# Attention and expert kernel rewritten: plain fp32 products, 64-row transposes, units of 1024 scores, layer 1 begun on half the tokens

## The diff under test

All four compute engines now follow tables of named tasks (`xT0@01` is a task and the PSUM banks that it fills; `S.6`, `T.6`, `PV.6` are a unit's scores, transposes and outputs). Layer 0 has two units of four pairs of heads for the first query tile and four units of two pairs for the second, layer 1 has eight units of two heads; each has 1024 scores a partition in two banks. Every transpose is made as two of 64 rows, into two banks. Projections are one plain fp32 product, so the splits are gone. GpSimd normalizes a whole bank with one tensor_tensor. Layer 1's k, q and v of the first token tile are placed before and between the last outputs of layer 0 and the second tile's layer norm. Its values go through DRAM instead of TensorE, its keys are copied to the other partition half by DMA. The experts' first weights (We1) are loaded after the layer-1 weights with no wait. There are 18 warm-up products instead of 10.

```diff
-WARM_START = 10
+N_PROB, N_TURNED, N_SIN = 5, 3, 4
+WARM_START = 18
+A_UNITS, B_UNITS, C_UNITS = range(0, 2), range(2, 6), range(6, 14)
+PE_ORDER = """
+    xT0@01 Q.0@2 K.0@3 K.2@4 S.2@56 Q.3@7 K.3@1 Q.2@0 thr@2 Q.1@3 S.1@46 K.1@7 V.0.1@5 S.0@10 T.2@23 S.5@74 V.0.0@5 V.1.0@6 S.3@32
+    T.1@15 PV.2@6 V.1.1@0 PV.1@5 T.0@12 S.4@03 PV.0@5 T.3@21 out0.0@4 T.5@75 PV.3@0 T.4@62 xT1.0@31 PV.5@4 q.0.1@5 k.0.0@7 PV.4@0
+    k.0.1@6 out0.1@2 v.0.0@3 q.0.0@1 tk.0@45 xT1.1@07 v.0.1@6 q.1.1@2 q.1.0@3 tq.0@70 k.1.0@1 logit@4 k.1.1@5 v.1.1@6 tq.1@20 S.6@73
+    S.8@14 v.1.0@6 tk.1@52 place@0 S.7@76 S.9@52 xe@3 dT@01 hid.1@7 T.6@30 S.11@15 S.10@23 PV.6@0 T.9@64 hid.0@1 T.8@24 S.13@06 T.7@34
+    PV.8@2 PV.9@3 PV.7@4 hT@17 S.12@36 T.10@45 eo@1 PV.10@7 out1.0@2 T.12@45 T.11@63 T.13@10 PV.12@7 PV.11@5 PV.13@4 comb@3 out1.1@6
+"""
...
-            def three(o, x_side, xh, xl, wh, wl, start=True, stop=True, low=None):
-                def one(x, w, first, last):
-                    a, b = (x, w) if x_side == "lhs" else (w, x)
-                    return pe.matmul(o, a, b, start=first and start, stop=last and stop)
-                one(xh, wh, True, False)
-                one(xh, wl, False, False)
-                if low is not None:
-                    pe.wait_ge(*low)
-                return one(xl, wh, False, True)
+            def product(o, a, b, start=True, stop=True):
+                return pe.matmul(o, a, b, start=start, stop=stop)
+            def turned(held, pieces):
+                for k, src in enumerate(pieces):
+                    for half in range(2):
+                        rows = slice(half * HALF, (half + 1) * HALF)
+                        last = pe.transpose(banks[held[half]][:, k * HALF:(k + 1) * HALF], src[rows, :], ident[rows, rows])
+                return last
...
+                    for a in range(2):
+                        col = (args[0] % 2 * 2 + a) * P
+                        last = product(o[:, a * T:(a + 1) * T], w0[:, piece, col:col + P], xT[0][:, :])
...
+                elif kind == "T":
...
+                    last = turned(held, [prob[:, u % N_PROB, b, c * P:(c + 1) * P] for b in range(2) for c in range(4)])
...
+                elif kind in ("k", "q", "v"):
...
+                    last = product(o[:, :], xT[1][:, tok], w1[:, piece, :])
...
-            def w_high(layer, piece):
-                act.wait_ge(w_loaded[layer][piece], 16)
-                act.activation(w_split[layer][:, 0, piece, :], w_raw[:, piece, :], ACT.Copy).then_inc(w_hi, 1)
...
+                elif kind == "nrm":
...
+                    n = 4 if u in A_UNITS else 2
+                    p = prob[:, u % N_PROB, b, :].rearrange("p (a t) -> p a t", a=n)
+                    ins = pool.tensor_tensor(p, p, rinv[:, u, b, 0:n].unsqueeze(2).broadcast_to([P, n, 512 // n]), ALU.mult)
...
+                for b in range(2):
+                    here, there = slice(b * DK, (b + 1) * DK), slice((1 - b) * DK, (2 - b) * DK)
+                    sp.dma_start(k1[there, t, 1, :, :], k1[here, t, 0, :, :]).then_inc(k_crossed[t], 16)
...
+                sp.dma_start(v_dram[t], v_tok[:, t, :]).then_inc(v_written[t], 16)
+                sp.wait_ge(v_written[t], 16)
+                sp.dma_start(v1[:, t * HPT:(t + 1) * HPT, :],
+                             v_dram[t].rearrange("(h n) (j d) -> (n j) h d", n=TPH, j=NJ)).then_inc(v_read[t], 16)
```

More of the change, by code:

```diff
@@ L64 @@
[L64 to L88, removed]
@@ new lines, with parsed @@
+"""
+POOL_ORDER = """
+    rs.0 xb nrm.2.1 nrm.2.0 nrm.1.0 nrm.1.1 nrm.0.0 nrm.0.1 nrm.3.1 nrm.3.0 nrm.5.1 nrm.5.0 nrm.4.0 nrm.4.1 rs.1 rot.1.0.1 rot.0.0.0
+    rot.0.0.1 rs.2 rot.1.0.0 rot.1.1.1 rot.1.1.0 rot.0.1.0 rot.0.1.1 nrm.6.0 nrm.6.1 nrm.8.0 nrm.7.0 nrm.9.0 nrm.9.1 nrm.8.1 nrm.7.1
+    nrm.11.0 nrm.10.0 nrm.10.1 nrm.13.1 nrm.11.1 nrm.12.1 nrm.12.0 nrm.13.0
+"""
+def parsed(table):
+    rows = []
+    for word in table.split():
+        name, _, held = word.partition("@")
+        kind, *args = name.split(".")
+        rows.append(((kind, *[int(a) for a in args]), [int(b) for b in held]))
+    return rows
@@ new lines @@
+ORDER = {engine: parsed(table) for engine, table in (("pe", PE_ORDER), ("act", ACT_ORDER), ("dve", DVE_ORDER), ("pool", POOL_ORDER))}
+ENGINE = {name: engine for engine, rows in ORDER.items() for name, _ in rows}
+HELD = {name: held for name, held in ORDER["pe"]}
+COPIES = ("xTc0", "Qc", "Kc", "Vc", "tc", "oc", "xTc1", "vc", "kc", "qc", "xec", "dTc", "hTc", "ys", "gelu")
+SIGNAL = {"S": "s_ready", "T": "t_ready", "PV": "pv_ready", "exp": "p_ready", "max": "max_ready", "rec": "rinv_ready", "nrm": "norm_ready",
+          "rope": "roped", "rot": "rotated", "rs": "rstd_ready", "xb": "xb_ready", "rexp": "route_exp", "xn": "xn_ready", "y": "y_ready"}
@@ new lines, in signal_of, with count_of, emptied_by @@
+def signal_of(name):
+    engine = ENGINE[name]
+    if name[0] in COPIES:
+        return "copied_" + engine
+    return SIGNAL.get(name[0], "task_ready" if engine == "pe" else "step_" + engine)
+def count_of(name):
+    rows = [n for n, _ in ORDER[ENGINE[name]]]
+    signal = signal_of(name)
+    return sum(signal_of(n) == signal for n in rows[:rows.index(name) + 1])
+def emptied_by(name, n):
+    kind, args = name[0], name[1:]
+    return {"xT0": ("xTc0", n), "Q": ("Qc", *args), "K": ("Kc", *args), "V": ("Vc", *args), "thr": ("thr1",), "S": ("exp", *args, n), "T": ("tc", *args, n),
+            "PV": ("oc", *args), "out0": ("x1", *args), "xT1": ("xTc1", *args, n), "k": ("rope", 0, *args), "q": ("rope", 1, *args), "v": ("vc", *args),
+            "tk": ("kc", *args, n), "tq": ("qc", *args, n), "logit": ("r0",), "place": ("r3",), "xe": ("xec",), "dT": ("dTc", n), "hid": ("gelu", *args),
+            "hT": ("hTc", n), "eo": ("ys",), "comb": ("moe",), "out1": ("y", *args)}[kind]
@@ L134, in build, with emptied_before @@
+def emptied_before(name):
+    rows = ORDER["pe"]
+    i = [n for n, _ in rows].index(name)
+    needed = []
+    for bank in HELD[name]:
+        before = [(n, held.index(bank)) for n, held in rows[:i] if bank in held]
+        needed += [emptied_by(*before[-1])] if before else []
+    return needed
 def build(nc, t_in, out):
@@ L141, in sem @@
             return ctx.enter_context(nc.semaphore(name))
[L144 to L150, removed]
+        w0 = sb("w0", [P, NW, PIECE])
+        w1 = sb("w1", [P, NW, PIECE])
         w_out = [sb(f"w_out{n}", [P, NJ, C]) for n in range(2)]
@@ L221, in build @@
         we1_loaded, we2_loaded, out_stored = sem("we1_loaded"), sem("we2_loaded"), sem("out_stored")
+        k_crossed, v_written, v_read = [[sem(f"{what}{t}") for t in range(NT)] for what in ("k_crossed", "v_written", "v_read")]
         zeroed = sem("zeroed")
[L223 to L237, removed]
@@ new lines, in build, with signal, news, due @@
+        signals = {n: sem(n) for n in sorted({signal_of(name) for rows in ORDER.values() for name, _ in rows})}
+        block = ctx.enter_context(nc.Block())
+        def signal(*name):
+            return signals[signal_of(name)], count_of(name)
+        def news():
+            reached = {}
+            def due(*name):
+                s, count = signal_of(name), count_of(name)
+                more = reached.get(s, 0) < count
+                reached[s] = max(reached.get(s, 0), count)
+                return more
+            return due
@@ L260, in _, with news_of_load, fresh, unit_of_layer1 @@
+        def news_of_load():
+            reached = set()
+            def fresh(s):
+                more = s.name not in reached
+                reached.add(s.name)
+                return more
+            return fresh
+        def unit_of_layer1(u):
+            t, n = divmod(u - C_UNITS[0], 4)
+            return t, 2 * n
+        def halves(a, n):
+            return a.rearrange("p (k q) -> p k q", q=HALF)[:, 0:n, :]
         @block.sync
         def _(sp):
+            due, fresh = news(), news_of_load()
@@ L291, in _ @@
+            for t in range(NT):
+                if due("y", t):
+                    sp.wait_ge(*signal("y", t))
                 sp.dma_start(out[t * P:(t + 1) * P, :], y_out[:, t, :]).then_inc(out_stored, 16)
@@ new lines, in scores @@
+            def scores(u, x_bank, y_bank):
+                two = (x_bank, y_bank)
+                if u in C_UNITS:
+                    t, h = unit_of_layer1(u)
+                    if due("qc", t, h // 4):
+                        pe.wait_ge(*signal("qc", t, h // 4))
+                    if due("kc", t, h // 4):
+                        pe.wait_ge(*signal("kc", t, h // 4))
+                    if fresh(k_crossed[t]):
+                        pe.wait_ge(k_crossed[t], 32)
+                    for a in range(2):
+                        for b in range(2):
+                            rows = slice(b * DK, (b + 1) * DK)
+                            last = pe.matmul(two[b][:, a * T:(a + 1) * T], q1[rows, t, h + a, :], k1[rows, t, :, h + a, :], start=True, stop=True)
+                    return last
```

(148 more changed lines are left out.)

968 lines of the change are left out of this document (339 added, 629 removed), and 5 rows, old and new, of the table TASKS.

## What the kernel has to compute

```python
# x: (8, 256, 128); 16 heads of 64; fp32 throughout
xn = layernorm(x)
q, k, v = (einsum('btc,chd->bhtd', xn, w) for w in (query_mat, key_mat, value_mat))
w = softmax(where(causal, einsum('bhtd,bhzd->bhtz', q, k) * 8, -inf))
x = x + einsum('bhtz,bhzd->bhtd', w, v).transpose(0, 2, 1, 3).reshape(B, T, -1) @ linear_m1 \
      + xn @ (ternary(weight) * alpha).T + bias          # threshold 0.7 * mean|weight|
xn = layernorm(x)                                        # layer 1
q, k, v = ((xn @ w.T).reshape(B, 16, 256, 64) for w in (wq, wk, wv))
# a plain reshape: a head holds 16 tokens, each cut into 16 pieces of 64 columns
w = softmax(rope(q) @ rope(k).T / 8)
x = x + (w @ rope_free(v)).reshape(B, 256, 1024) @ wo.T \
      + switch_moe(xn, Wg, W1, W2)                       # top 1 of 8 experts, 32 slots each, tanh gelu
```

## Baseline

| | before |
|---|---|
| runs, median (lowest to highest) | 115.28 us (115.17 to 115.4) |
| the profiled execution's own time | 115.97 us |
| its span on the slowest core, 5 | 114.2 us |
| spans of the eight cores | 111.6 to 114.2 us |
| granted TensorE clock, mean by core | 0.969 to 0.985 |
| busy: TensorE matmul | 102.2 us (89%), 832 instructions |
| busy: TensorE weight load | 77.4 us (68%), 832 |
| busy: VectorE | 74.7 us (65%), 255 |
| busy: ScalarE | 69.2 us (61%), 219 |
| busy: GpSimd | 76.5 us (67%), 94 |
| DMA | 9.88 MB, 10940 packets |

### Its profile

One profiled execution on the slowest core, in us unless ns is written; L12 is line 12 of the kernel. 1 busy time (PEld: TensorE's weight loads), 2 busy tenths in 40 slices (PEclk: granted clock), 3 DMA queues, 4 the chain that ended last, 5 costly groups with the idle time before them and its releaser, 6 DMA issues.

```text
span 114.2 us, 2536 instructions; the slowest of 8 cores (111.6 to 114.2 us)
## 1 busy us (share of the span) xinstructions
PE 102.2 (89%) x832; PEld 77.4 (68%) x832; DVE 74.7 (65%) x255; ACT 69.2 (61%) x219; POOL 76.5 (67%) x94
## 2 busy tenths in 40 slices
PE   6929989999969979999896789988997999999991
PEld 6818968765538746668554486975776765598891
DVE  0532685899983376999648658996669698226231
ACT  4052927778574637389856389499883679933110
POOL 0200557869999669799973999897897668960000
PEclk9999999999995899999999999999999999999999
DMA  1998999900000000000005899990000000000001
GB/s 51 178 262 236 335 260 278 283 17 3 0 0 6 0 3 0 0 0 0 6 0 119 250 245 328 274 246 18 0 0 6 0 0 0 6 0 0 6 0 46
DMA packets 10940, 9.88 MB, mean 87 GB/s; under 512 B 816, under 2 KB 8112, under 8 KB 10928
## 3 DMA queue, kind: packets, MB, share of 16 engines
q1 hardware_dynamic: 10928, 9.72, 31.7%
HBM read 9.59 MB, written 0.13 MB: 85 GB/s over the span
## 4 chain that ended last, share of the span: by engine, by line
PE 38%; DVE 22%; POOL 10%; ACT 9%; issue 7%; DMA 6%; SPq 5%; ACTq 0%; DVEq 0%
ACT prob L840 7%; DMA bias<-in_bias_dram 6%; PE ps_T L502 5%; POOL prob L928 5%; PE ps_O L530 4%; POOL qkv L939 4%; PE ps_S L481 3%; PE ps_S L478 3%; PE ps_M L301 3%; DVE nmax L702 3%; PE ps_O L522 3%; PE ps_M L408 2%; PE ps_T L301 2%; SPq L266 2%; PE ps_S L436 2%
## 5 line engine op out<-in xcount | busy, mean ns | idle before, releaser
L840 ACT ACTIVATE prob<-ps_S,nmax 128x256 f32<-128x256 f32 (+1 forms) x64 | 27.9, 448 | 9.4 <-DVE nmax L702 4.7
L931 POOL TENSOR_SCALAR prob<-prob,rinv 128x256 f32<-128x256 f32 x32 | 29.0, 924 | 4.7 <-DVE rinv L708 4.7
L928 POOL TENSOR_SCALAR prob<-prob,rinv 128x128 f32<-128x128 f32 (+1 forms) x32 | 24.1, 765 | 3.4 <-DVE rinv L708 3.4
L502 PE MATMUL ps_T<-ident,prob 128*128 128x128 f32 x112 | 17.4, 280 | 0.8 <-POOL prob L928 0.8
L918 POOL TENSOR_TENSOR w_split<-w_raw,w_split 128x256 fp32r<-128x256 f32 (+1 forms) x14 | 11.1, 803 | 8.5 <-ACT w_split L807 8.4
L502 PEld LDWEIGHTS ps_T<-ident,prob 128*128 128x128 f32 x112 | 12.5, 140 | 6.3 <-issue 3.1
L840 ACT ACTIVATION_READ_ACCUMULATOR prob<-ps_S,nmax 128x1 f32 x64 | 13.2, 206 | 0.0
L708 DVE RECIPROCAL rinv<-rsum 128x1 f32<-128x1 f32 (+1 forms) x48 | 6.9, 157 | 9.4 <-ACT prob L840 9.3
L700 DVE CUSTOM_DVE_ANT_0 ps_S<-ps_S,mask 128x128 f32<-128x128 f32 (+1 forms) x32 | 10.8, 376 | 2.8 <-PE ps_S L478 2.7
L807 ACT ACTIVATE w_split<-w_raw 128x512 fp32r<-128x512 f32 x12 | 7.5, 628 | 7.1 <-DMA w_raw<-in_w_dram 7.0
L702 DVE TENSOR_REDUCE nmax<-ps_S 128x2 f32<-128x512 f32 x16 | 10.2, 681 | 1.5 <-PE ps_S L481 1.4
(11 more groups left out here) (158 smaller groups left out, 189.9 us busy)
## 6 DMA issues: line engine op xcount, KB each, us to landing
w_raw<-in_w_dram SPq DMA_DIRECT2D x12, 256.0 KB, 5.4
we<-in_We_dram SPq DMA_DIRECT2D x1, 2048.0 KB, 12.1
we<-in_We_dram SPq DMA_DIRECT2D x8, 256.0 KB, 6.8
w_out<-in_lin_dram SPq DMA_DIRECT2D x1, 512.0 KB, 7.5
w_out<-in_wo_dram SPq DMA_DIRECT2D x1, 512.0 KB, 7.3
cos_k<-in_cos_k_dram SPq DMA_DIRECT2D x1, 256.0 KB, 4.6
sin_k<-in_sin_k_dram SPq DMA_DIRECT2D x1, 256.0 KB, 5.9
routing_sb<-in_routing_dram SPq DMA_DIRECT2D x1, 208.0 KB, 6.1
```

Of the source, the lines that this page charges most:

```text
L502: last = pe.transpose(o[:, dst * P:(dst + 1) * P], src[:, b * P:(b + 1) * P], ident[:, :])
L840: ins = act.activation(p[:, lo:hi], o[:, lo:hi], ACT.Exp, bias=nm[:, n:n + 1], scale=-1.0 if k < 2 * N0 else 1.0, accum_out=rs[:, n:n + 1])
L928: ins = pool.tensor_scalar(p[:, 0:keys], p[:, 0:keys], r[:, 0:1], None, ALU.mult)
L931: ins = pool.tensor_scalar(p[:, a * T:(a + 1) * T], p[:, a * T:(a + 1) * T], r[:, a:a + 1], None, ALU.mult)
```

## A guess before measuring

TensorE was taken to bound the kernel, with matmuls busy 102.2 of 114.2 us. The terms: 115.3 - 5 (projections) - 2 (values' transposes) - 3 (half transposes) + 2 (warm-up) - 3 (waits) = 104 us; 97 to 112 in 8 of 10 cases.

## Timing with the edit

New time over old: 0.8797, so faster.

The changed kernel takes 102.05 us (median of 11 runs, 101.44 to 103.81) against 116.18 us of the kernel before, run beside it (10 runs). The ratio is 0.8797, 95% interval 0.8748 to 0.8847: faster by 12%.

The account below looks back on a forecast made before the run.

Parts of the forecast that it names:

- Plain fp32 products take 5 us off TensorE: Projections on TensorE: 120 fp32r products cost 26.5 us, plain fp32 ones about 21 us with the small ones, so 5 us go.
- this relief: ScalarE, VectorE and GpSimd: the splits leave them, GpSimd has fewer, larger normalizations and a smaller part in the waits; no size.
- Half transposes save 3 us of at most 9.5: Roughly 145 other blocks, about 19 us: half if row groups ran side by side, unchanged if weight loads set pace; 3 us.
- The values' transposes leave, 2 us: Layer 1 on TensorE: the 16 blocks that turned the values, 0.13 us each, leave, saving 2 us.
- Warm-up adds 2 us: Eight more warm-up products at 0.22 us or more add about 2 us, some where TensorE waits for the layer norm anyway.
- Less waiting at the start and, by layer 1 begun on half the tokens, at the layers' border, 3 us: Free time at the start and 1.9 us around the layers' border get partly filled; 3 us for both together.
- such a wait, for the keys' copy: Slower case: in its fixed order TensorE idles for softmax, keys' copy or values' DRAM way; about 118 us, slower by over 2%: 0.11.
- a longer path only: Units twice as large lengthen each way from scores to outputs; part of the slower case of about 118 us.

Follow-up runs that it names:

- run 16: Not a follow-up run: in "makes TensorE run 16 records of one kind" the word is a verb, so no change or time belongs to it.

## Looking back

### Why the prediction was right in its time, and which of its steps were wrong

The prediction was 104 us and the kernel takes 102.05. It took TensorE for the limit. In the changed kernel that holds: TensorE's busy time fell by 14.4 us (102.2 to 87.8) and the span by 14.8. The main cause of the outcome is this fall of TensorE's work, made usable by less work on the other engines, GpSimd above all (76.5 to 41.4 us busy). By their rows, most of the fall is half transposes (5.3 us on the probability blocks, 1.9 on the blocks of layer 1's queries and keys), the values' transposes that left (2.5) and longer runs of one kind in layer 0 (about 4); eight more warm-up products take 2.6 back.

Taking parts back shows that the changed kernel needs both sides. With whole transposes back alone, 112 blocks took 14.7 us instead of 9.4 and the time rose from 102.05 to 108.2; with GpSimd's old normalization back alone it rose to 112.2. Adding a part alone to the kernel before gave nothing: with the new normalization it took 119.75 against 116.12 us, GpSimd 23.5 us less busy and TensorE still at 102.5; with half transposes in layer 1 only it took 116.37 against 115.4. Not tried in the kernel before were half transposes in layer 0, longer runs, plain products without splits, or two parts together. My reading of these tests, which none of them shows by itself, is that the engines' chains lie one right behind the other there, and taking away one leaves the next. The costs of taking parts back (6, 10 and 10 us) add up to more than the 14 us gained and must not be read as shares.

Step by step:

- *Plain fp32 products take 5 us off TensorE.* Wrong, and the worst step. The projections fell from 24.9 to 24.1 us. A plain product of 512 columns took 1.01 us and three fp32r ones 0.85 (256 columns: 0.49 and 0.42); at these prices the plain form costs TensorE 3.8 us more. With three products put back and no splits, the kernel took 101.02 us, the same. The step went wrong in three places. It scaled 128-column rows up to 0.9 us for 512. It took for the fp32r products the whole busy time of a line, in which 12 records were the small products of the ternary weight and the gate (2.1 us) and the first twelve of 256 columns took 3.29 us, where twelve later ones took 1.9. And its sum left the small products out on the other side: its own prices give 21.1 to 21.5 us before they are added (1.3 us in the changed kernel), so 4 us and not 5. What the plain product buys is the work of the splits on ScalarE, VectorE and GpSimd: with the weights' part of it put back, in places that I chose, the time was 112.4 us. The prediction named this relief but gave it no term.
- *Half transposes save 3 us of at most 9.5.* Right in sign, too small: 16 half pieces take 0.64 us where eight whole blocks took 1.02, so 0.080 for 0.128 us a block, 5.3 us for the 112 probability blocks and 6.2 us of the kernel's time. The 32 blocks of layer 1's queries and keys, also in this term, fell from 4.7 to 2.8 us. The Trainium skill, "TensorE: Matmul & The Clock Gate", The mechanism (of packing), says that weight loads overlap running products only when the row group differs. The two halves of a block take different halves of the rows, and 0.080 against 0.128 us is in line with that, though no run here shows the overlap itself.
- *The values' transposes leave, 2 us.* The group of 16 had 2.5 us of busy time in the trace before; no run isolates it.
- *Warm-up adds 2 us.* Too large: busy time rose from 4.6 to 7.2 us, but TensorE waited for the layer norm before as well, and the first projection started at 8.98 instead of 8.49 us.
- *Less waiting at the start and, by layer 1 begun on half the tokens, at the layers' border, 3 us.* In sum it did not come. The kernel before had begun layer 1 on half the tokens too, with about 7.8 us of TensorE's work ahead of layer 0's last addition, against 2.9 us after; no run isolates the new order. TensorE's idle time in sum did not fall (12.0 and 11.6 us), because a new wait took the place of the old ones. In the fixed order of the DMA queue the second tile's keys, ready at 60.8 us, were issued at 63.3 behind 8.1 us of weight issues; TensorE stood for 5.7 us and ran the next 16 score records in 3.79 us instead of 1.95, at a granted clock of 0.50. With those weights loaded at 18 us the kernel takes 95.4 us and TensorE is idle for 5.9 us of its span of 93.1: less waiting elsewhere did come, and this one wait hid it. The prediction had named such a wait, for the keys' copy, as part of the way to a slower kernel; it came, and was outweighed.
- *Not in the sum: run lengths.* A unit of 1024 scores was read as a longer path only. It also makes TensorE run 16 records of one kind instead of 2 to 8: four output records took 0.37 us in layer 0 of before, and 16 take 1.02 after. By such rows of the two chains layer 0's scores and outputs, the same products in both kernels, take 12.3 us instead of 16.3. With ten pairs of tasks issued in turns the changed kernel took 118.2 us, with 11.0 us more of TensorE's busy time for the same instructions; by its rows, changing between outputs and half transposes makes about 5.4 us of that, and the rest was not taken apart.

So 104 was a sum in which a gain on the projections 4 us too large and a missed loss of 6.6 us at the keys' copy stood against a transposes' term about 4 us too small, a missed gain of about 4 us from run lengths, and the other engines' relief, which no term held. That these came out within 2 us of the measured time was luck.

### What to carry to other kernels

Here every engine was over 60% busy, and no part could be costed alone. In such a kernel, ask of each engine whether it would hold the stage once the others were relieved, and test a part both ways, taken back from the new kernel and alone in the old one. Count how often TensorE changes between kinds of tiles, not only its products. Issue a transfer that somebody waits for ahead of bulk loads in the same queue, or move the bulk to where the queue is idle: here that was worth 6.6 us.

### What the runs showed of the hardware that was not expected

- One plain fp32 product is slower on TensorE than three fp32r ones of the same shape: 1.01 against 0.85 us at 512 columns, 0.49 against 0.42 at 256.
- GpSimd multiplies 512 columns by broadcast reciprocals in one tensor_tensor in 1.04 us; a tensor_scalar with a column of scalars takes 0.93 us for 256 columns and 0.61 for 128.
- Changing between 64-column outputs and 64-row transposes costs TensorE about 0.11 us each way; changing between scores and transposes, both of 64 rows, under 0.03.
- Eight issues of 256 KB each held the DMA queue for 8.1 us at 55 us and for 19.9 us at 18 us, behind a load of 2 MB.
